# Decoder layer on one core: the passage into the attention regrouped, its clearing rewritten, and one addition moved

## The edit

- `early_vector`, `early_tensor` and `early_scalar` are cut into parts that are called inside a step: the split of the weights and of context 0 (WEIGHTS) moves from DVE's end of step 14 to behind the second mask of step 15; the keys of sequence 0 (KEYS) from the end of step 15 to PE's place behind level 3 and ACT's place behind the copy of onT; the split of context 1 (CONTEXT) from DVE's end of step 15 into step 16; ACT's eviction of the values (VALUES) into step 17, behind the rstd.
- Tiles that are cleared are written as 32-bit words through a flat view (KS, QS); the clearing in the attention block is dealt out anew between DVE (three QS) and POOL (three KS), and the copy of the identity and of the mask columns of V (13 DVE instructions) goes to ACT (3 instructions), behind 24 small semaphore instructions.
- GLA's kept rows go to `m.xres` by a DMA instead of POOL's addition of `bo_rows` (the last group by a copy on POOL); POOL adds `bo_rows` in the attention, one sequence in each step, two steps ahead of its use, and DVE waits for it.
- SyncE's order at the start of the attention: the store of the keys of sequence 1 first, then ones rows, the stack of sequence 1, and `Wo_units` and `upper` behind it; PE and DVE wait for these two only at sequence 1's step instead of at the block's start.
- SyncE's GLA loop is unrolled two steps further.

```diff
@@ -143,6 +143,11 @@
+def heads(a):
+    return a[:, :].rearrange("p (h n) -> p h n", h=NH)
 def shared_tiles(nc, m, ctx):
@@ -172,9 +177,11 @@
         + [(f"xp{k}{i}", [128, KE, GT], F32R) for k in range(2) for i in range(2)],
-        [("KS00", [SHIFT_ROW + 1, NH, SC], BF16), ("QS00", [SHIFT_ROW + 1, NH, S], BF16), ("V0", [128, 2, CHUNKS, NH * VW + 1], F32)])
+        [("KS00", [SHIFT_ROW + 1, NH * SC], BF16), ("QS00", [SHIFT_ROW + 1, NH, S], BF16), ("V0", [128, 2, CHUNKS, NH * VW + 1], F32)])
     m.gla = {**g1, **g2}
     m.att = {**a1, **a2}
+    m.flat00 = m.att["KS00"]
+    m.att["KS00"] = heads(m.flat00)
     names = ("w_here ready cleared ones_done ones_in w_high w_low ctx_clear ctx_in ctx_high ctx_low k_ps q_ps v_ps k_sb q_sb v_sb k1 k_rest k2 k3 q1 q_rest q2 q3 "
@@ -242,11 +252,12 @@
-    if g == 15:
+    if g == KEYS:
         pe.wait_ge(s["w_low"], 2)
...
         keys(0, 1, b)
+    if g == 15:
         pe.wait_ge(s["k_sb"], 1)
@@ -277,7 +288,7 @@
-    if g == 14:
+    if g == WEIGHTS:
         dve.wait_ge(s["w_here"], 6 * 16)
@@ -288,7 +299,7 @@
         split_context(0)
-    if g == 15:
+    if g == CONTEXT:
         split_context(1)
@@ -310,16 +321,18 @@
-    if g == 15:
+    if g == KEYS:
         act.wait_ge(s["ready"], 1)
...
         keys(0, 1, b)
+    if g == 15:
         queries(0, 0, a)
...
         queries(1, 0, a)
+    if g == VALUES:
         values(0, b)
@@ -345,8 +358,8 @@
         pool.wait_ge(gla["v_ps"], GROUPS)
-        pool.memset(t["QS00"][:, :, :], 0.0)
-        pool.memset(t["KS00"][:, :, :], 0.0).then_inc(s["cleared"], 1)
+        pool.memset(t["QS00"][:, :, :].bitcast(F32), 0.0)
+        pool.memset(m.flat00[:, :].bitcast(F32), 0.0).then_inc(s["cleared"], 1)
     if g == 15:
@@ -436,6 +449,12 @@
                     sp.dma_start(xr[k][:, :, :], io["x"][bass.ds(g * 2, 2), :, :].rearrange("b s e -> s b e")).then_inc(xr_in[k], 16)
+                if there(g - 2, N - 1):
+                    sp.wait_ge(s["x1_done"], g - 1)
+                    apart(sp, m)
+                    after(sp, s["x1_kept"], (g - 2) * 16)
+                    apart(sp, m)
+                    sp.dma_start(m.xres[:, bass.ds((g - 2) * 2, 2), :], x1[k][:, :, :]).then_inc(s["x1_kept"], 16)
                 if there(g + 4, N):
@@ -443,7 +462,7 @@
                     early_sync(sp, g, m, io, s)
-            steps(sp, -2, 2, N - 4, N, step)
+            steps(sp, -2, 4, N - 4, N + 1, step)
@@ -527,6 +546,8 @@
                         mm.then_inc(s["a_ps"], 1)
+                    if l == 3 and isinstance(g, int) and g == 15:
+                        early_tensor(pe, KEYS, m)
                 if isinstance(g, int) and g == 1:
@@ -589,7 +610,7 @@
                         after(dve, s["x1T_ps"], g - 3)
-                        after(dve, s["x1_kept"], g - 3)
+                        after(dve, s["x1_kept"], (g - 3) * 16)
                         for b in range(2):
@@ -622,6 +643,8 @@
                     bn.then_inc(s["mv_done"], 1)
+                if isinstance(g, int) and g == 16:
+                    early_vector(dve, CONTEXT, m)
                 if there(f, N):
@@ -664,6 +687,8 @@
                 masked(1)
+                if isinstance(g, int) and g == 15:
+                    early_vector(dve, WEIGHTS, m)
                 if there(f, N):
@@ -683,8 +708,6 @@
                     dve.tensor_tensor(blocks(dist[:, LEVELS - 1], run), blocks(cum, run), cuts(cum, run), ALU.subtract).then_inc(s["dist_done"], 1)
-                if isinstance(g, int):
-                    early_vector(dve, g, m)
             steps(dve, -2, 4, N - 2, N + 2, step)
@@ -703,6 +726,8 @@
                     act.activation(rstd[:, of, :], lnv[:, of, :], ACT.Exp, scale=-0.5).then_inc(s["rstd_done"], 1)
+                if isinstance(g, int) and g == 17:
+                    early_scalar(act, VALUES, m)
                 if there(n, N):
@@ -735,6 +760,8 @@
                     act.activation(onT[:, :, :], g1_bank[:, 0:W].rearrange("p (k n) -> p k n", k=KE), ACT.Copy).then_inc(s["onT_sb"], 1)
+                if isinstance(g, int) and g == 15:
+                    early_scalar(act, KEYS, m)
                 if there(g - 2, N):
@@ -780,10 +807,10 @@
                     cut_x(g + 3, nk, (half + k + 2) * 16)
-                if there(g - 2, N):
-                    pool.wait_ge(s["x1_done"], g - 1)
-                    pool.tensor_tensor(m.xres[:, bass.ds((g - 2) * 2, 2), :], x1[k][:, :, :], m.bo_rows[:, :, :], ALU.add).then_inc(s["x1_kept"], 1)
+                if isinstance(g, int) and g == N + 1:
+                    pool.wait_ge(s["x1_done"], N)
+                    pool.tensor_copy(m.xres[:, B - 2:B, :], x1[k][:, :, :])
+                    pool.wait_ge(s["x1_kept"], (N - 1) * 16)
                 if there(f, N):
@@ -833,7 +861,8 @@
     idb = sb("idb", [128, 128], BF16)
-    KS = [[sb(f"KS{k}{j}", [SHIFT_ROW + 1, NH, SC], BF16) if k or j else m.att["KS00"] for j in range(2)] for k in range(2)]
+    flat = [[sb(f"KS{k}{j}", [SHIFT_ROW + 1, NH * SC], BF16) if k or j else m.flat00 for j in range(2)] for k in range(2)]
+    KS = [[heads(a) for a in row] for row in flat]
     QS = [[sb(f"QS{k}{j}", [SHIFT_ROW + 1, NH, S], BF16) if k or j else m.att["QS00"] for j in range(2)] for k in range(2)]
@@ -899,11 +928,6 @@
         def _(sp):
-            sp.dma_start(wo[:, :, :], io["Wo_units"]).then_inc(s["w_here"], 16)
-            sp.dma_start(upper[:, :], io["c_upper"]).then_inc(s["w_here"], 16)
-            sp.wait_ge(s["ones_done"], 2)
-            sp.dma_start(KS[0][0][SHIFT_ROW:SHIFT_ROW + 1, :, :], ones[:, :]).then_inc(s["ones_in"], 16)
-            sp.dma_start(KS[0][1][SHIFT_ROW:SHIFT_ROW + 1, :, :], ones[:, :]).then_inc(s["ones_in"], 16)
@@ -934,30 +958,50 @@
+                def store_queries(p):
+                    if there(p + 2, N):
+                        sp.wait_ge(s["q3"], p + 3)
+                        apart(sp, m)
+                        sp.dma_start(qscr[bass.ds((p + 2) * 2, 2)].rearrange("b c t p n -> p (b c t) n"), qp[:, :, :, :, :].rearrange("p b c t n -> p (b c t) n")).then_inc(s["qscr_in"], 16)
                 for j in range(2):
                     b = p * 2 + j
+                    first, second = (isinstance(b, int) and b == x for x in (-2, -1))
                     keep_tokens(b - 2, j)
+                    if second:
+                        shift_row(b + 1, 1 - j, nk)
+                        store_queries(p)
                     if there(b + 3, B):
...
                         sp.dma_start(kscr[bass.ds(b + 3, 1)].rearrange("a c t p n -> p (a c t) n"), kp[:, :, :, :].rearrange("p c t n -> p (c t) n")).then_inc(s["kscr_in"], 16)
+                    if first:
+                        sp.wait_ge(s["ones_done"], 1)
+                        sp.dma_start(KS[0][0][SHIFT_ROW:SHIFT_ROW + 1, :, :], ones[:, :]).then_inc(s["ones_in"], 16)
+                        sp.wait_ge(s["cleared"], 2)
+                        sp.dma_start(KS[0][1][SHIFT_ROW:SHIFT_ROW + 1, :, :], ones[:, :]).then_inc(s["ones_in"], 16)
+                        sp.wait_ge(s["ones_done"], 2)
+                        load_stack(b + 3, p + 1 + j, 1 - j, nk)
+                        sp.dma_start(wo[:, :, :], io["Wo_units"]).then_inc(s["w_here"], 16)
+                        sp.dma_start(upper[:, :], io["c_upper"]).then_inc(s["w_here"], 16)
                     if there(b + 5, B):
...
                         sp.dma_start(ctxr[:, 0:SC], io["ctxT"][:, bass.ds((b + 5) * SC, SC)]).then_inc(s["ctx_in"], 16)
-                    shift_row(b + 1, 1 - j, k if j == 0 else nk)
-                    if j == 0 and there(p + 2, N):
-                        sp.wait_ge(s["q3"], p + 3)
-                        apart(sp, m)
-                        sp.dma_start(qscr[bass.ds((p + 2) * 2, 2)].rearrange("b c t p n -> p (b c t) n"), qp[:, :, :, :, :].rearrange("p b c t n -> p (b c t) n")).then_inc(s["qscr_in"], 16)
-                    if isinstance(b, int) and b == -1:
-                        sp.wait_ge(s["cleared"], 2)
+                    if first:
+                        sp.wait_ge(s["cleared"], 3)
+                        sp.wait_ge(s["ones_done"], 3)
                         for i in range(2):
                             sp.dma_start(KS[1][i][SHIFT_ROW:SHIFT_ROW + 1, :, :], ones[:, :]).then_inc(s["ones_in"], 16)
-                    if there(b + 3, B):
+                    if not second:
+                        shift_row(b + 1, 1 - j, k if j == 0 else nk)
+                    if j == 0 and not first:
+                        store_queries(p)
+                    if there(b + 3, B) and not first:
@@ -968,7 +1012,6 @@
         def _(pe):
-            pe.wait_ge(s["w_here"], NW)
             for _ in range(LEAD):
@@ -1075,6 +1118,8 @@
+                                if isinstance(b, int) and b == 1:
+                                    pe.wait_ge(s["w_here"], NW)
                                 pe.wait_ge(s["aN_done"], b)
@@ -1086,15 +1131,12 @@
         def _(dve):
```

(38 more changed lines are left out.)

## The computation

```python
def _L0_attn_ref(x, ...):            # gated linear attention, 2 heads of 128
    u = x @ W_in.T
    v, q, lg = jnp.split(u, 3, axis=-1)
    q = silu(q); f = sigmoid(lg); k = 1.0 - f; g = log_sigmoid(lg)
    o = _gla_scan(q, k, v, g)        # S = exp(g) * S + k v ; o = q S, along the tokens
    o = layernorm(o * sigmoid(x @ W_g1.T @ W_g2.T)) * ln_w
    return o @ W_out.T

def _L0_xattn_ref(q, k, v, ...):     # cross-attention, 16 heads of 16
    scores = (q @ Wq + bq) (k @ Wk + bk)^T / sqrt(16)
    out = softmax(scores) @ (v @ Wv)       # + bv
    return out @ Wo + bo

def _L0_ffn_ref(x, ...):             # 256 -> 1024 -> 256, gelu, with products of 16 tokens added to the weights
    ...

x = _layernorm(x + _L0_attn_ref(x))
x = _layernorm(x + _L0_xattn_ref(x, ctx_512))
x = _layernorm(x + _L0_ffn_ref(x))
```

## Baseline

| | |
|---|---|
| three executions | 982.48, 985.05 (median), 985.39 us |
| the profiled execution | 985.89 us, span 984.1 us |
| mean granted TensorE clock | 0.955 of full speed |
| busy over the span | PE 90%, PEld 75%, DVE 81%, ACT 59%, POOL 59% |
| DMA | 97.54 MB, mean 99 GB/s |

### Its profile

The page is one execution under the profiler, slowest core; times in us unless marked ns, Lnnn a source line. Parts: engine busy times, 40 slices in busy tenths (PEclk is TensorE's granted clock), DMA queues, the critical chain, the costliest instruction groups (busy, mean ns, idle before and its releaser), DMA issues. The chain is left out here.

```text
span 984.1 us, 28176 instructions
## 1 busy us (share of the span) xinstructions
PE 884.9 (90%) x9208; PEld 738.8 (75%) x9208; DVE 797.0 (81%) x1622; ACT 581.7 (59%) x1236; POOL 580.0 (59%) x665
## 2 busy tenths in 40 slices
PE   3699999999537999999999999999856999999996
PEld 2689999998535777777777777777534888888985
DVE  3689999998657788889888888888836888888884
ACT  0778877786222777888888878787642133323331
POOL 3878888788396466666666666665012444444331
PEclk9799999999767999999999999999975999999999
DMA  5110111101056777887777777787203000000001
GB/s 144 39 29 21 39 37 38 37 9 49 17 151 167 181 179 192 202 191 188 187 189 190 185 186 184 192 197 186 65 7 105 5 14 13 23 23 23 23 20 38
DMA packets 84279, 97.54 MB, mean 99 GB/s; under 512 B 33091, under 2 KB 77317, under 8 KB 81029
## 3 DMA queue, kind: packets, MB, share of 16 engines
q1 hardware_dynamic: 84212, 96.69, 38.9%
HBM read 68.63 MB, written 27.87 MB: 98 GB/s over the span
## 5 line engine op out<-in xcount | busy, mean ns | idle before, releaser
L1135 DVE TENSOR_REDUCE nm<-bank 112x1 bf16<-112x375 f32 (+1 forms) x352 | 244.7, 721 | 47.9 <-PE bank L1035 47.6
L1169 ACT ACTIVATE PT<-bank 128x448 f32<-128x448 f32 x384 | 204.8, 545 | 64.3 <-PE bank L1048 57.9
L1035 PE MATMUL bank<-KS,QS 126*112 126x375 bf16 x512 | 146.1, 338 | 6.0 <-DVE nm L1135 3.4
L1048 PE MATMUL bank<-QS,KS 127*128 127x112 bf16 x1536 | 140.5, 214 | 4.0 <-ACT PT L1169 2.3
L1572 POOL TENSOR_TENSOR hT<-h,hT 128x448 fp32r<-128x448 f32 x64 | 79.0, 1247 | 108.7 <-DVE hT L125 108.7
L1048 PEld LDWEIGHTS bank<-QS,KS 127*128 127x128 bf16 x1536 | 96.5, 98 | 38.8 <-ACT PT L1169 11.5
L1537 ACT ACTIVATE h<-bank,b 128x448 f32<-128x448 f32 x64 | 40.6, 635 | 111.0 <-PE bank L1400 111.0
L132 PEld LDWEIGHTS bank<-w,hT 128*112 128x112 f32 x768 | 93.8, 178 | 9.0 <-issue 6.0
L125 POOL CAST kp<-kf 128x375 bf16<-128x375 f32 x64 | 31.8, 497 | 115.8 <-DMA k_parts<-kp 70.0
L1013 PE MATMUL bank<-PT,V 128*17 128x112 f32 (+1 forms) x3072 | 99.6, 262 | 0.1
L132 PE MATMUL bank<-w,hT 128*112 128x256 f32 x768 | 96.9, 284 | 1.5 <-POOL hT L1572 1.5
(11 more groups left out here) (184 smaller groups left out, 1964.8 us busy)
## 6 DMA issues: line engine op xcount, KB each, us to landing
k_parts<-kp SPq DMA_DIRECT2D x32, 562.5 KB, 5.1
KS<-k_parts SPq DMA_DIRECT2D x32, 562.5 KB, 5.3
KS<-k_parts SPq DMA_DIRECT2D x32, 375.0 KB, 6.1
ctxr<-in_ctxT SPq DMA_DIRECT2D x32, 187.5 KB, 3.1
KS<-k_parts SPq DMA_DIRECT2D x32, 187.5 KB, 6.2
q_parts<-qp SPq DMA_DIRECT2D x16, 336.0 KB, 3.6
QS<-q_parts SPq DMA_DIRECT2D x32, 168.0 KB, 5.8
xT<-in_xT SPq DMA_DIRECT2D x16, 224.0 KB, 2.9
```

The source lines that it names most:

```text
L1035: mm = pe.matmul(mx_bank[bank_of(g, h - first)][0:S, 0:SC], QS[kk][jj][0:SHIFT_ROW, h, :], KS[kk][jj][0:SHIFT_ROW, h, :], start=True, stop ...
L1048: mm = pe.matmul(st_bank[slot % 2][:, i * S:(i + 1) * S], KS[k][j][:, u * 4 + i, CHUNK[c]:CHUNK[c] + 128], QS[k][j][:, u * 4 + i, :], star ...
L1135: dve.tensor_reduce(nm[:, first:first + n], src, AX.X, ALU.max, negate=True).then_inc(s["max_done"], 1)
L1169: act.activation(PT[(j * SLOTS + slot) % RING][:, :], st_bank[slot % 2][:, 0:W], ACT.Exp).then_inc(s["pt_done"], 1)
```

## On the chip

Faster: a run takes 1.5% less time than it did.

The changed kernel takes 969.59 us (median of four, 968.33 to 971.65) against 985.22 us before: ratio 0.9845, 95% interval 0.9815 to 0.9875. The profiled execution has a span of 968.2 us; before it was 984.1 us.

What follows compares the result with a forecast made beforehand. The prediction took PE to bound both blocks outside the passage from about 244 to 315 us. Its terms, 8 + 12 - 1.5, gave a gain of some 18.5 us and a forecast of 967 us, range 960 to 975.

Steps and rivals of the forecast that it cites:

- PE bounds GLA: GLA outside the passage: PE's timeline has no gaps, so the change acts only where PE idles, about 244 to 315 us.
- GLA's end gives 8 us: End of GLA: the block was to end at about 274 instead of 282.0 us, 8 us earlier.
- about 5 from steps 15 to 17: GLA's last steps: split behind the second mask meets landed weights, no long POOL clearing beside it; about 5 us off.
- 21 us from the attention block's start to the first score: Attention's start: first score 21 us behind the block's start instead of about 33, a gain of 11 to 12.
- the forecast 2: Attention's start: PE's first matmul 2 us behind the block's start, instead of 7.4 waiting for Wo and upper.
- Values and queries: Attention's start, between the first matmul and the maxima: 4.5 us.
- The loads of the next stacks may return a microsecond or two: Attention after the first score: loads of the next stacks may give back a microsecond or two of the gain.
- POOL's added half-size addition costs almost nothing: Every attention step: about 0.7 us of POOL for 32 sequences, almost no cost since PE is full and POOL 62% busy.
- The strongest rival of the forecast: Attention steps: POOL's addition delays keys, stacks and PE each time, costing 22 us, kernel about 988 us; chance of slower 0.03.
- the 8 forecast for GLA: First term of the sum: GLA's block ends 8 us earlier, at about 274 us.
- the 12 for the attention's start: Second term of the sum: 12 us from a shorter way to the first score, by waits removed.
- the minus 1.5 for the next stacks: Last term of the sum: 1.5 us given back by the loads of the next stacks.

## Afterwards

### Why the time fell as forecast, and which steps of the sum were off

The forecast was 967 us (960 to 975), a gain of 18.5; measured are 969.59 us, a gain of 15.6. The direction and the range held, but the sum did so because misses on both sides nearly cancelled.

The main cause of the measured outcome is that three separate stretches became shorter, none of them by most of the gain: GLA's steps without POOL's addition, the end of GLA without a long clearing beside DVE's split, and the new start of the attention block. With POOL's addition put back into GLA the kernel took 975.06 us, with the bf16 clearing and the split of the weights both put back at the end of GLA 973.41, and with the old start of the attention block 975.47. Against 969.59 these are 5.5, 3.8 and 5.9 us, together 15.2; by the ratios to the kernel before on the same chip they are 4.0, 4.8 and 6.8 us, together 15.7. Each ratio has an interval of about 3 us on either side, so the size of a single part is rough; that each part exists is read from the timelines.

- **That PE bounds GLA, so that nothing in its loop counts: wrong, and it left out about 4 us.** The forecast took a PE row without gaps as proof that PE is the limit. DVE was busy 13.43 of the 13.58 us of a GLA step as well. One of its subtractions, with inputs in SBUF, lasts 1.43 us while POOL adds the bias and 0.35 us without that addition. With the addition gone the step is 13.21 us, DVE at 12.60, and with the addition put back into GLA alone it was 13.58 us again, DVE at 13.43. The Trainium skill says that POOL's "SBUF interfaces" are "Shared with VectorE (contention with DVE instructions in a 2-port perf mode or with two SBUF inputs)" (GPSIMD Engine Reference, section 1, Specifications); the subtraction has two SBUF inputs, and by that rule, the trace agrees: 1.43 against 0.35 us.
- **That GLA's end gives 8 us: it gave 5.1** (9.0 us at the start of the attention block, less the 3.9 that were there at step 14). The forecast took about 5 from steps 15 to 17, which leaves 3 for POOL behind them; they gave 3.9 and 1.2. It gave two reasons for step 15: the moved split meets weights that have landed, and no clearing on POOL lies beside it. The first costs nothing that can be seen: with the split back at the end of step 14 and the clearing in 32-bit words, DVE waited 0.79 us for the weights, and the kernel took 969.84 us. The second counts: with the clearing in bf16 as well it took 973.41, and a cast of 0.29 us then lasts 2.17 us, until POOL's 5.09 us of clearing end. So a short clearing is enough without the new place. The new place alone might be enough too, as that bf16 clearing ends at 241.92 us and the moved split begins at 246.59; no run shows it. PE's idle time in step 15, 8.48 us in the kernel before, was 7.27 with both put back (the kernel before also had POOL's addition ahead of its clearing), 5.27 with the split alone put back, and 3.55 in the changed kernel. The Trainium skill says of a Vector-engine memset that it "takes one cycle per element whatever the dtype", so that zeros pay as 32-bit words (VectorE: DVE Perf Modes, section Zero memsets can be issued as uint32). The traces show the same on POOL: 6000 elements bf16 for each partition in 5.10 us, the same bytes as 3000 elements fp32 in 2.60.
- **Two costs in these steps weren't counted.** Context 1 is now split between the statistics and the normalisation of step 16, 1.6 us of DVE (258.19 to 259.83 us) in its chain; 0.7 of it because its subtraction lasts 1.27 us beside POOL's split of the queries instead of the 0.55 us that the same work on context 0 takes at 248.25. The gain fell from 8.8 us at step 15 to 7.8 at step 16. And PE, after 3.46 us of idle time there, fell to the lower clock: the window below is of the changed kernel (length, busy us and instructions of PE, PEld, DVE, ACT and POOL, granted clock, DMA share, GB/s), where 8 matmuls took 3.59 us instead of 1.98. These 1.6 us came back, as ACT evicts the values behind the last step's statistics instead of ahead of them: the gain is 6.1 us at PE's first matmul of the values and 7.7 at these statistics (275.82 against 268.12). At the end of the block POOL added 1.2 us: it does one copy of 0.61 us in place of an addition of 1.26, and the addition that stood ahead of its last key split (1.28 us) is gone.

```profile
262.00:265.20 3.20, 3.20 (x10) 2.38 (x9) 0.00 (x0) 0.54 (x1) 0.00 (x0) 0.50 0.97 214
```

- **21 us from the attention block's start to the first score: right in the sum, by two misses that cancelled.** It was 21.2 us, and 32.8 in the kernel before; with the old start alone put back it was 33.1. PE's first matmul comes 3.9 us behind the start instead of the forecast 2: the forecast laid all 7.4 us that PE stood in the kernel before to the loads of Wo and `upper`, but `upper` landed at about 285.9 us and PE began 3.8 us after it, behind the 24 semaphore instructions that stand ahead of its first matmul in both kernels. The maxima took 9.1 us (281.68 to 290.82) instead of 11.5. Values and queries (4.5 us) and the transposed row (3.7) were as forecast.
- **"The loads of the next stacks may return a microsecond or two": mis-sized, 7.8 us were returned (6.8 counted from the first score).** The lead over the kernel before was 21.6 us when PE transposed the maxima of sequence 1 and 13.8 us at sequence 2. PE waits 5.91 us for the stack of sequence 2 (its split keys and queries, loaded back from DRAM as rows) and then runs 4.7 us at half clock (0.50). The forecast laid out only the path to the first score. The stack has a path of its own from the block's start: POOL's clearing (until 281.2 us), query split, key split (until 291.7), SyncE's order, store (292.66), load (298.44). Counted from the block's start that path became 5.6 us shorter at the store and 6.0 at the load, the one to the first score 11.6, and the attention keeps about the smaller gain. One of the additions moved to POOL stands in it with 0.72 us; with the addition back in GLA the wait was 5.28 us. Shortening the path at two places (DVE clears one more stack instead of POOL, and SyncE stores queries and keys ahead of the maxima's row) took the wait away and won 3.65 us at that point, of which 1.6 were left six sequences later; lengthening POOL's clearing by 5.0 us delayed PE by 2.3 us at the stack (0.5 of it was there before the first score) and 1.3 at the end; the median, 970.43 us, can't be told from 969.59. So the path is shown, but it isn't rigid. What takes up the slack was not separated. During the wait the DMA engines are 97% busy, and with the row of maxima (3.5 KB) sent right behind a store of 562.5 KB PE waited 2.43 us for it. Contention of the transfers is therefore likely, and was only argued.
- **That POOL's added half-size addition costs almost nothing in the attention: right.** Four sequences take 51.69 us before (399.74 to 451.43) and 51.71 after (413.69 to 465.40), PE busy throughout, while POOL's busy time rises from 33.73 to 37.68 us. From sequence 2 to sequence 31 it takes 375.80 us before and 375.64 after. The strongest rival of the forecast, 988 us by a cost in every step, is refuted by this. The one place where the addition shows is the start, as said above.
- **Not forecast: 1.9 us behind the attention's last sequence.** The instructions there are the same. Of these, 1.6 us lie where the profiled execution before had a lower granted clock: 0.80 and 0.92 in the two windows of the kernel before, 1.00 in those after. No run makes the change the cause: in the seven profiled kernels with the change, whole or in part, the stretch from the last sequence's transpose to the end lasts 270.4 to 272.9 us, against 272.7 before, with the same instructions in it. So these 1.9 of the 15.9 us by the spans may be chance between executions.

```profile
770.50:774.00 3.50, 2.19 (x11) 1.98 (x12) 3.43 (x4) 0.00 (x0) 3.50 (x3) 0.80 0.00 0
774.00:786.00 12.00, 12.00 (x90) 11.73 (x90) 7.94 (x12) 2.02 (x5) 0.56 (x1) 0.92 0.02 5
```

As a sum, in us: the 8 forecast for GLA became 9.0, made of 3.9 in its steps that weren't forecast and 5.1 at its end; the 12 for the attention's start was 11.6 at the first score; the minus 1.5 for the next stacks became minus 6.8 from there to sequence 2; and 2.1 came after it, 1.9 of them behind the last sequence. That is 15.9 by the spans.

### What to carry to other kernels

A row without gaps on one engine doesn't make it the only limit: look at the busy time of every engine over one period, and where a second one is as full, ask which of its instructions last longer than their like. When the path to a stage's first result is cut, lay out the path of the second and third tile too (who clears, splits, stores and loads them, and in which queue order); the smallest gain among the paths is kept. Clear in 32-bit words where the tile allows it, and put clearing on POOL where DVE has no casts in SBUF beside it.

### What the runs showed of the hardware

- POOL's work in SBUF holds DVE up severalfold: an fp32 cast of 0.29 us lasts 2.17 us beside POOL's clearing, and a subtraction of 0.35 us 1.43 us beside POOL's addition. POOL's addition itself is slowed little (1.28 to 1.46 us).
- Not every pair collides. In the changed kernel POOL clears from 275.86 to 281.20 us; a cast of 0.35 us lasts 1.44 us in that time, but the subtraction with two inputs in SBUF behind it keeps its 0.55 us, the same that lasted 1.27 us beside POOL's split of the queries.

```profile
277.22 1.44 DVE L125 CAST ctxp<-ctxr 128x376 fp32r<-128x376 f32 x1
278.81 0.55 DVE L1152 TENSOR_TENSOR ctxp<-ctxr,ctxp 128x376 fp32r<-128x376 f32 x1
```

- POOL's clearing costs by element, not by byte: 5.10 us for 6000 elements of bf16 in each partition, 2.60 us for the same bytes as 3000 of fp32.
- After 5.91 us of PE idle time the granted clock stood at 0.50 (1.2 of 2.4 GHz) over the next 4.7 us, in which a group of four score matmuls took 0.58 us instead of 0.36: a wait costs more than its own length.
